# Keys and dca values of the third cross-attention computed ahead for all blocks and kept in DRAM

**Profiler page.** How to read it: one execution, slowest core, us unless ns; L and a number is a source line. 1 busy time by engine, 2 the same in 40 slices (tenths; PEclk the granted TensorE clock), 3 DMA queues, 4 the chain that set the end, 5 groups by cost and what they waited for, 6 DMA issues and landing times.

```text
span 2021.6 us, 44946 instructions
## 1 busy us (share of the span) xinstructions
PE 1912.5 (95%) x15558; PEld 1514.9 (75%) x15558; DVE 1643.8 (81%) x4453; ACT 1262.5 (62%) x3209; POOL 794.6 (39%) x1160
## 2 busy tenths in 40 slices
PE   5999999999999999998999889997999999999998
PEld 3777889899988888886998667895565566566656
DVE  7888989998889997786555669874888998898897
ACT  3878979788945454553664556864666656656652
POOL 7432030000011222232136777412877666657540
PEclk8999999999999999999999899998999999999999
DMA  9000420000053355332221101024767454555540
GB/s 314 2 3 3 159 99 2 2 2 2 2 173 122 125 185 177 108 123 93 92 79 43 33 28 43 2 100 162 228 217 224 135 166 155 189 163 182 164 146 24
DMA packets 223642, 215.82 MB, mean 107 GB/s; under 512 B 25934, under 2 KB 198120, under 8 KB 222392
## 3 DMA queue, kind: packets, MB, share of 16 engines
q1 hardware_dynamic: 197176, 129.29, 21.0%
q0 software_dynamic: 26240, 83.65, 11.6%
HBM read 115.85 MB, written 96.99 MB: 105 GB/s over the span
## 4 chain that ended last, share of the span: by engine, by line
PE 62%; DVE 13%; issue 7%; DMA 5%; POOL 5%; ACT 5%; SPq 4%; another core or an unknown queue 0%; DVEq 0%; ACTq 0%; POOLq 0%
PE pb L1157 5%; PE pb L1134 5%; PE pb L1106 5%; PE pb L1090 5%; PE pb L1008 3%; PE pb L1035 3%; PE pb L1149 3%; PE pb L1142 3%; SPq L872 2%; PE pb L1099 2%; PE pb L1324 2%; PE pb L1208 2%; PE pb L1217 1%; PE pb L1268 1%; PE pb L1045 1%
## 5 line engine op out<-in xcount | busy, mean ns | idle before, releaser
L2462 POOL TENSOR_SCALAR sm<-sm 128x1 f32<-128x1 f32 x128 | 34.2, 267 | 360.7 <-DVE sm L1749 359.9
L1516 ACT ACTIVATE areaB<-i128h,workB 128x128 f16<-128x128 f16 x512 | 156.6, 395 | 0.7
L2534 POOL DMA_DIRECT2D turn<-workA x64 | 37.4, 584 | 273.5 <-DVE workA L2046 273.3
L1677 ACT ACTIVATE workA<-pb,workA 128x128 f32<-128x128 f32 x256 | 113.8, 458 | 49.2 <-DVE workA L2343 45.3
L1090 PE MATMUL pb<-areaB 128*128 128x128 f32 x1024 | 123.3, 277 | 1.2 <-ACT workB L1506 1.2
L1324 PE MATMUL pb<-areaA,workA 128*128 128x256 f32 x512 | 121.3, 384 | 1.8 <-ACT workA L1668 1.7
L1134 PEld LDWEIGHTS pb<-xT,areaA 128*128 128x128 f32 x1024 | 119.2, 192 | 4.6 <-issue 4.1
L1134 PE MATMUL pb<-xT,areaA 128*128 128x128 f32 x1024 | 122.4, 276 | 0.0
L1543 ACT ACTIVATE workA<-workA 128x128 f32<-128x128 f32 x256 | 99.5, 393 | 36.0 <-DVE workA L2033 31.4
L1468 ACT ACTIVATE areaA<-pb 128x512 f32<-128x512 f32 x192 | 105.4, 606 | 24.0 <-PE pb L1008 23.3
L1106 PE MATMUL pb<-areaB,workB 128*128 128x256 f32 x512 | 115.8, 385 | 4.8 <-DVE workB L2010 4.8
(11 more groups left out here) (424 smaller groups left out, 5677.4 us busy)
## 6 DMA issues: line engine op xcount, KB each, us to landing
turn<-workA POOLq DMA_DIRECT2D x64, 256.0 KB
workA<-turn SPq DMA_DIRECT2D x256, 64.0 KB
turn3q<-workA POOLq DMA_DIRECT2D x64, 256.0 KB, 2.7
workB<-turn3q SPq DMA_DIRECT2D x256, 64.0 KB, 2.2
turn3k<-areaA POOLq DMA_DIRECT2D x64, 256.0 KB, 2.7
workA<-turn3k SPq DMA_DIRECT2D x256, 64.0 KB, 2.1
turn3p<-areaA POOLq DMA_DIRECT2D x64, 256.0 KB, 2.8
rows_in<-areaB SPq DMA_DIRECT2D x7, 2048.0 KB, 14.2
```

The costliest lines, as they stand in the source:

```text
L1516: m = eng.activation(u.far[:, g], i128h[:, :], ACT.Square, bias=u.at[b % 2][:, 8 * c + g:8 * c + g + 1])
L1677: m = eng.activation(u.P[i][:, h], p[:, h * 128:(h + 1) * 128], ACT.Exp, accum_out=u.den[i][:, h:h + 1], bias=u.nb[i][:, h:h + 1], scale=u ...
```

**Timings so far.**

- median of 3 runs: 2004.32 us (2004.18 to 2004.98)
- profiled execution: time, span: 2023.5 us, 2021.6 us
- mean granted TensorE clock in it: 0.983 of full
- TensorE matmul / weight load: 1912.5 / 1514.9 us (95% / 75%)
- VectorE, ScalarE, GpSimd: 1643.8, 1262.5, 794.6 us (81%, 62%, 39%)

**Computes.**

```python
y_dca, y_main = y[:, -16:, :], y[:, :-16, :]
kv_dca = (y_dca @ Wkv_dca + bkv_dca).reshape(b, 16, 2, H, HD)
k_dca, v_dca = _ln(kv_dca[:, :, 0], kn_dca_w, kn_dca_b), kv_dca[:, :, 1]
q = _ln((x @ Wq + bq).reshape(b, s1, H, HD), qn_w, qn_b)          # x is LN(x) here
k = _ln((y_main @ Wk + bk).reshape(b, s2, H, HD), kn_w, kn_b)
v = (y_main @ Wv + bv).reshape(b, s2, H, HD)
ctx = _attn(q, k, v) + _attn(q, k_dca, v_dca)      # softmax(q k^T / 4) v, per head
return ctx @ Wo + bo
# _ln(t) = (t - mean) * rsqrt(var + 1e-6) * w + b over the 16 channels of a head
```

**Patch.**

**A new stage 10** computes keys ahead, in 18 key blocks (`KEYS = NB + 2`). Key blocks 0 and 1 hold the 256 dca tokens of all sequences (8 sequences each), gathered by GpSimd in `4.init` into `u10.last`; their product is 512 columns wide and gives keys and values. Key blocks 2 to 17 are the contexts of sequences 0 to 15 with `wk` alone, 256 columns. Each has the steps `k`, `ka`, `kv`, `kc`, `kt`, which do what qk, na, nb, nc, tqk do for the key half, and `ks`, in which SyncE stores the transposed keys to `keys4` in DRAM (and the dca values to `vals4`). They stand among the expert tiles: in TensorE's order `10.k.0` is ahead of the first tile, `10.kt.0` and `10.kt.1` beside tile 12, `10.kt.2` after the transposes of tile 14, the last `10.kt` after the last tile. In SyncE's order `10.ks.0` follows the load of tile 12, `10.ks.1` and `10.ks.2` that of tile 16.

**The blocks of stage 4** keep q alone: qk two products instead of four, na, nb, nc of 256 columns and 16 variances, tqk four transposes and one eviction, vp one product and one eviction (main). SyncE loads the block's keys (`kl`) and the 16 rows of dca values (`vl`) from DRAM; `mx` waits for the first, `pv` for the second. The copy into `cd` in `4.lnB` is gone, and `wd` is the dca weight itself.

**Once.** The biases become three rows (`bq`, `bk`, `bd`), so `4.cw.2` has three centrings of 16 heads instead of one of 32; `4.cw.3` loses the two subtractions of `wd`. All of `4.cw` stands ahead of `3.rk.15` now. `4.init` stands ahead of `3.sc.12` to `3.sc.15`, GpSimd's last four scatters.

**Order.** All five strings are new. In the stages that the change doesn't touch otherwise, they differ in places too. In TensorE's, `5.h.8.1`, `5.h.9` and `5.xT.11` come after `4.out.15`; before they were ahead of it (with `5.h.9.1` after it in both).

The diff, without the strings of `ORDER`, the allocation of buffers and repeated forms:

```diff
+KEYS = NB + 2
+    10: (("k", 1, "T"), ("ka", 1, "AV"), ("kv", 1, "VG"), ("kc", 1, "V"), ("kt", 1, "TA"), ("ks", 1, "S")),
-    (4, "tqk"): lambda b, c: (("tq", 1), ("tk", 2)),
+    (4, "tqk"): lambda b, c: (("tq", 1),),
+    (10, "k"): lambda b, c: (("k", 7),),
+    (10, "kt"): lambda b, c: (("kt", 7),),
+        keys4 = nc.dram_tensor("turn_keys4", (NB, 128, 4, 128), F32).ap()
+        vals4 = nc.dram_tensor("turn_vals4", (NB * 16, 256), F32).ap()
...
+            def keys_out(b):                                     # SyncE
+                d.wait_ge(*freed(10, "kt", b))
+                kT = u10.kT[b % 2]
+                if b < 2:
+                    for t in range(4):
+                        eng.dma_start(keys4[8 * b:8 * b + 8, :, t, 112:128].rearrange("b p n -> p b n"),
+                                      kT[:, t].rearrange("p (b n) -> p b n", b=8)).then_inc(S["k_d"], 16)
+                    eng.dma_start(vals4[128 * b:128 * (b + 1)], u4.y[b]).then_inc(S["k_d"], 16)
+                else:
+                    eng.dma_start(keys4[b - 2][:, :, 0:112], kT[:, :, 0:112]).then_inc(S[f"hbm{b % 2}"], 16)
+            def keys_in(b):
+                d.wait_ge(S["k_d"], 160)
+                d.wait_ge(S[f"hbm{b % 2}"], 16 * (b // 2 + 2))
+                if b >= RQ:
+                    d.wait_ge(*full(*last_square(4, "st", b - RQ)))
+                eng.dma_start(u4.kT[b % RQ], keys4[b]).then_inc(S[f"row_in{b % RQ}"], 16)
+            def vals_in(b):
...
+                eng.dma_start(u4.vt[b % RV][112:128, :, 17:33],
+                              vals4[16 * b:16 * b + 16].rearrange("p (h e) -> p h e", e=16)).then_inc(S[f"hbm{2 + b % RV}"], 16)
...
@@ small_heads, TensorE: qk, vp, tqk
-                        eng.matmul(p[:, 256:512], cx, w.wk, start=True, stop=False)
-                        eng.matmul(p[:, 256:512], u.cd[b % 3], w.wd[:, 0:256], start=False,
-                                   stop=True).then_inc(full(s, "qk", b)[0], 1)
-                        eng.matmul(p[:, 0:256], cx, w.wv, start=True, stop=False)
-                        eng.matmul(p[:, 0:256], u.cd[b % 3], w.wd[:, 256:512], start=False,
-                                   stop=True).then_inc(full(s, "v", b)[0], 1)
+                    eng.matmul(p[:, 0:256], cx, w.wkv[:, 256:512] if s == 0 else w.wv, start=True,
+                               stop=True).then_inc(full(s, "v", b)[0], 1)
-                    for a, tag in ((0, "tq"), (1, "tk")):
+                    p = room(s, "tq", b)
+                            t.wait_ge(S[f"row_in{b % RQ}"], 64 * NB + 16 * (b // RQ + 1))
...
+            def early_keys(step, b):                             # TensorE
+                if step == "k":
+                    t.wait_ge(S["l2_cw"], 1)
+                    p = room(10, "k", b)
+                    if b < 2:
+                        t.wait_ge(S["l2_init"], 1)
+                        m = eng.matmul(p[:, :], u10.last[b], w4.wd, start=True, stop=True)
+                    else:
+                        m = eng.matmul(p[:, 0:256], ctxT[:, (b - 2) * 128:(b - 1) * 128], w4.wk, start=True, stop=True)
+                else:
+                    t.wait_ge(S["l2_y"], b + 1)
+                    p = room(10, "kt", b)
+                    for j in range(4):
+                        m = eng.transpose(p[:, j * 128:(j + 1) * 128], kp4[:, j * 128:(j + 1) * 128], ident)
...
@@ ScalarE
-                            eng.activation(dst[:, :, 0:112], src[:, :, 0:112], ACT.Identity, scale=w4.nwc[:, 1:2], bias=w4.nwc[:, 4:5])
-                            eng.activation(dst[:, :, 112:128], src[:, :, 112:128], ACT.Identity, scale=w4.nwc[:, 2:3],
-                                           bias=w4.nwc[:, 5:6]).then_inc(freed(4, "tk", b)[0], 1)
-                    for k in range(2):
-                        m = eng.activation(u.vt[b % RV][:, :, 17 * k:17 * k + 16], src, ACT.Copy, scale=side[k])
+                    eng.activation(u.vt[b % RV][:, :, 0:16], src, ACT.Copy, scale=in_main).then_inc(freed(4, "v", b)[0], 1)
+            def early_keys(step, b):
+                if step == "ka":                                 # square of the 256 columns
...
+                    a.wait_ge(*full(10, "kt", b))
+                    if b in (2, 3):
+                        a.wait_ge(S["k_d"], 160)
+                    elif b >= 4:
+                        a.wait_ge(S[f"hbm{b % 2}"], 16 * (b // 2))
@@ VectorE
-                    centre(w.bqk, 32)
+                    for ap in (w.bq, w.bk, w.bd):
+                        centre(ap, 16)
-                    eng.tensor_tensor(w.wd[:, 0:256], w.wd[:, 0:256], w.wk, ALU.subtract)
-                    eng.tensor_tensor(w.wd[:, 256:512], w.wd[:, 256:512], w.wv, ALU.subtract)
-                eng.tensor_tensor(y, bank(4, "qk", b)[:, :], w.bqk, ALU.add).then_inc(freed(4, "qk", b)[0], 1)
+                    v.wait_ge(S["k_d"], 160)                     # blocks 0 and 1 only
+                eng.tensor_tensor(y, bank(4, "qk", b)[:, 0:256], w.bq, ALU.add).then_inc(freed(4, "qk", b)[0], 1)
@@ GpSimd
+                    for k in range(2):
+                        eng.tensor_copy(u10.last[k]..., ctxT[...][:, 8 * k:8 * k + 8, 112:128])
-                eng.tensor_copy(u.cd[b % 3][:, 112:128], ctxT[:, b * 128 + 112:(b + 1) * 128]).then_inc(S["l2_cm"], 1)
-                eng.tensor_tensor(va, va, neghalf[:, 0:32], ALU.pow).then_inc(S["l2_rs"], 1)
+                eng.tensor_tensor(va, va, neghalf[:, 0:16], ALU.pow).then_inc(S["l2_rs"], 1)
```

More of the change, by code:

```diff
@@ L336, in program @@
         bank_free = [ctx.enter_context(nc.semaphore(f"bank_free{k}")) for k in range(8)]
-        x_in = [S[f"x_in{j}"] for j in range(4)]
+        x_in = [S[f"hbm{j}"] for j in range(4)]
         x_part = ((0, 2), (2, 6), (6, 11), (11, 16))
@@ L576, in program @@
         u4.kT = [carve(512).rearrange("p (k n) -> p k n", n=128) for _ in range(RQ)]
-        u4.cd = [carve(128) for _ in range(3)]
+        u10 = Bag()
+        u10.kp = [carve(512) for _ in range(2)]
+        u10.kT = [carve(512).rearrange("p (k n) -> p k n", n=128) for _ in range(2)]
+        u10.y = [carve(256) for _ in range(2)]
+        u10.sq = [carve(256).rearrange("p (h e) -> p h e", e=16) for _ in range(2)]
+        u10.last = [ap.rearrange("p h e -> p (h e)")[:, 0:128] for ap in u10.sq]
+        u10.va = [area[0][:, 4032 + 16 * k:4048 + 16 * k] for k in range(2)]
         w5, u5 = Bag(), Bag()
@@ L1904, in small_heads, with early_keys @@
                     add_out(s, b)
+            def early_keys(step, b):
+                u = u10
+                if step == "ka":
+                    v.wait_ge(S["l2_cw"], 1)
+                    v.wait_ge(*full(10, "k", b))
+                    if b < 2:
+                        eng.tensor_copy(u4.y[b], bank(10, "k", b)[:, 256:512])
+                    else:
+                        v.wait_ge(S["l2_sq"], b - 1)
+                        v.wait_ge(S["l2_y"], b - 1)
+                    eng.tensor_tensor(u.y[b % 2], bank(10, "k", b)[:, 0:256], w4.bd if b < 2 else w4.bk,
+                                      ALU.add).then_inc(freed(10, "k", b)[0], 1)
+                elif step == "kv":
+                    if b >= 2:
+                        v.wait_ge(S["l2_y"], b - 1)
+                    v.wait_ge(S["l2_sq"], b + 1)
+                    eng.tensor_reduce(u.va[b % 2], u.sq[b % 2], AX.X, ALU.add).then_inc(S["l2_var"], 1)
+                else:
+                    v.wait_ge(S["l2_init"], 1)
+                    v.wait_ge(S["l2_rs"], b + 1)
+                    if b >= 4:
+                        v.wait_ge(*full(10, "kt", b - 2))
+                    kp4 = u4.qp[b] if b < 2 else u.kp[b % 2]
+                    eng.tensor_tensor(kp4.rearrange("p (h e) -> p h e", e=32)[:, :, 0:16],
+                                      u.y[b % 2].rearrange("p (h e) -> p h e", e=16), bc(u.va[b % 2], 2, [128, 16, 16]),
+                                      ALU.mult).then_inc(S["l2_y"], 1)
             def peer(step, b, c):
@@ L2472, in small_heads @@
                     if s == 4:
[L2473 to L2474 removed]
+                        for k in range(2):
+                            eng.memset(u10.kp[k], 0.0)
                     for k in range(RV):
@@ L2487, in small_heads @@
                         ones = ones_sq[:, 0:16].unsqueeze(2)
+                        g.wait_ge(*ctx_here(0))
+                        g.wait_ge(*ctx_here(NB - 1))
+                        for k in range(2):
+                            eng.tensor_copy(u10.last[k].rearrange("p (b n) -> p b n", n=16),
+                                            ctxT[:, :].rearrange("p (b n) -> p b n", n=128)[:, 8 * k:8 * k + 8, 112:128])
                         for j in range(2):
```

284 lines of the change are left out of this document (155 added, 129 removed), and 4 rows, old and new, of tables (STEPS, TAKEN).

**Forecast.** TensorE's work and its waits were taken to bound the kernel (busy 95%, 62% of the chain). The terms summed to -12.0 us from the profiled 2023.5, scaled by 0.9905 to 1992 us; likeliest 1985 to 2000, range 1978 to 2014.

**Outcome.** The edit saved 1.3% of the run time.

The kernel after takes **1977.9 us** (median of 4 runs, 1976.2 to 1981.3) against 2004.3; the ratio is 0.9868, 95% interval 0.9854 to 0.9882.

A forecast was written before the change was run, and what follows sets the result against it.

The forecast's parts named there:

- D, the orders: Every stage's new order, also where nothing else changes: little to win or lose, 6 us either way allowed as width.
- TensorE's -27.6 us: Third attention: three products and four transposes removed from each of 16 blocks save TensorE 27.6 us.
- +2.5 not given back: Third attention from 1142 us on: leaning more on VectorE takes off a tenth of TensorE's gain, 2.5 us.
- Added to the expert stage, +16.5: Expert tiles: TensorE's added key products and transposes cost 16.5 us, all counted because it is packed there.
- +1 and +1: Expert tiles: 1 us for later evictions, 1 us for a tile's load queued behind the key stores.
- The start of the tiles, +3.5: First expert tile: VectorE's centring, now all ahead of the table, delays it by 3.5 us (0 to 5.4).
- Order behind 4.out.15, -2.9, hidden: End of third attention: ternary work moved behind its last output saves 2.9 us, hidden under 24 us of weight loads.
- Rival A: Third attention: other engines' evictions and latencies set its pace, so TensorE only waits longer; above 2008 us, chance 0.20.
- The start of the third attention, -6: First blocks of the third attention: shorter pows on the chain and narrower key work save 6 us.
- The transfers: Expert tiles: 64-byte key store pieces at 17 ns each stay hidden, with 1 us for a queued tile load.
- Rival B: Expert tiles: slow 64-byte key stores lose 12 to 17 us, leaving no change, 2004 to 2009 us; chance 0.08.
- Rival C: Third attention: GpSimd's pow was the pace, a further 10 to 15 us gained, 1979 to 1984 us; chance 0.14.

The follow-up runs named there:

- a_old_head: The kernel after with the old orders up to each engine's last step of stages 0 to 2: 1990.8 us.
- a_old_tail: The kernel after with the old orders behind each engine's last step of stage 4: 1987.5 us.
- a_old_ends: The kernel after with the old orders in stages 0 to 2 and behind each engine's last step of stage 4: 2002.9 us.
- b_new_ends: The kernel before with the new orders in stages 0 to 2 and behind its last step of stage 5, keys still made per block: 1985.5 us.
- before_again: The kernel before, unchanged, profiled a second time: span 2002.8 us, time 2004.6 us.
- a_pe_back: The kernel after with TensorE's removed third-attention work put back as work whose result isn't used: 1992.7 us.
- a_pow32: The kernel after with a pow of 32 columns instead of 16 in each block of stage 4, the second half unused: 2002.4 us.
- a_no_keys: The kernel after without stage 10, its blocks loading a weight matrix in place of keys and dca values: 1958.0 us.
- a_late_cw: The kernel after with VectorE's 4.cw.1 to 4.cw.3, its first key block steps and GpSimd's first pow moved behind the first tiles' first products: 1988.9 us.
- b_pow16: The kernel before with the pow of step nb over 16 columns instead of 32, keys left unscaled: 2002.9 us.
- b_tq_late: The kernel before with 6.tq.0 moved behind 7.mp.0.1 in ScalarE's order: 2002.0 us.
- b_out_early: The kernel before with five steps moved behind the third attention, in the orders of TensorE, ScalarE and VectorE: 2003.6 us.
- a_pow8: The kernel after with the pow of step nb in stage 4 over 8 of its 16 columns: 1975.4 us.

**Why the prediction was wrong.**

The direction was right; the step that failed is **D, the orders**: "I see little to win or lose; ... I allow 6 us either way, as width". Most of the 26 us are theirs: 12.9 and 9.6, from a_old_head and a_old_tail against after; 25 together in a_old_ends; 17.8 from the other side, in b_new_ends. The argument for it was TensorE's busy share, 97 to 99% in most stages. It does not hold where the gain lay: in before, the share was 89% over the first 300 us and 87% in the turn:

```profile
0.00:300.00 300.00, 266.36 (x3775) 211.57 (x3776) 247.90 (x763) 221.85 (x450) 104.62 (x195) 0.98 0.28 98
1349.80:1457.40 107.60, 93.12 (x648) 65.52 (x646) 73.55 (x159) 59.14 (x146) 55.42 (x94) 0.94 0.63 208
```

Part of this idle time was made up of single waits of 3 to 8 us. Apart from the load at the start, which after waits for as well (7.7 us), the two longest in these stretches had a slow clock behind them (0.93 over 250 to 300 us; 0.89 over 1380 to 1410 in before_again). One of them could be read ahead of the result, on the chain of before at 263 us, with the place of `2.mb.0` in the new string beside it.

Point by point, for the change itself, whose -12.0 us were measured as -4 (profiles), 0 (old orders elsewhere) and -8 (new ones elsewhere):

- *TensorE's -27.6 us, and +2.5 not given back.* From the first mx to `4.out.15` it is 25.2 us less in after than in before_again, as forecast ("some 25 us less"). But this number hangs on more than the cause that the forecast gave it: a_pe_back, which puts TensorE's work back and nothing else, costs 14.8, so its removal alone leaves 12.8 us ungiven in the place of 2.5. The other engines' work was narrowed with it, and a_pow32 shows that the stage needs that too (24.5 us). Rival A named the mechanism; it holds by half. That the stretch came out at 25 is in part luck.
- *Added to the expert stage, +16.5, with +1 and +1: 18.5.* a_no_keys measures 19.9. Right. The centring is not in that number, since a_no_keys keeps it.
- *The start of the tiles, +3.5.* It was 7.0, and the centring is at most 1.5 of it (a_late_cw). On the chain of after ahead of the first tile stand 0.9 us of centring and otherwise steps of the router and of the shared expert, whose order is new. TensorE is busy there for 24.7 against 21.5 us, with no more of the shared expert to do: some 0.9 us are the first key product, and the granted clock is 0.95 against 1.00. It is idle for 3.7 us more. Which step of the new order causes the delay wasn't tried. (The last piece, `4.cw.3`, stands behind `3.rk.15` in VectorE's string, not ahead of it as said above, and ahead of `3.tab`.)
- *Order behind 4.out.15, -2.9, hidden.* Not tried alone. TensorE's wait for the fourth attention's weights was 3.2 us in before_again and 0.4 in after, which agrees.
- *The start of the third attention, -6.* From 4.qk.0 to the first mx it is 17.1 us in before_again (17.0 in the first profile) and 9.4 in after, 7.7 less. The number looks right, but the term was no gain of its own. TensorE was busy for 16.1 of those 17.1 us, with the shared expert and the products of blocks 0 to 2, and is busy for 8.3 us less in after: by the costs of the earlier trace rows, some 3.9 us are removed work that the -27.6 already holds, and some 4.4 us are the shared expert's, now done earlier. The pow stood on the chain of before, but TensorE was idle for only 1.0 us ahead of the first mx in before_again. The clock of 0.75 that I read in the 32 us behind it is 0.89 in the second profile: part of it belonged to the execution and not to the kernel.
- *The sum.* With nothing for the start and 7.0 for the tiles, the forecast's own terms give -2.5 us, near the -4 of the profiles.
- *The transfers.* Rival B is out: 3.2 us to landing. I had counted 14 key stores of 512 pieces; there are 16, and their pieces are of 448 bytes (112 keys). The rule of the Trainium skill (DMA: Bandwidth & Descriptors, Specifications) on transfers under 512 bytes would slow these stores; no wait in the trace ends with them, so it did not show in the time, and whether it holds for them no run shows.
- *Rival C.* The time came out below 1985, where it had put it, and for another reason. (Its own 1979 to 1984 was added up wrongly: 1992 less 10 to 15 is 1977 to 1982.) The pow is not the pace of the kernel before (b_pow16: 0.4 us, at most 4). The kernel after still rests on its narrowing (a_pow32: 24.5 us).

Open: which of the steps in the turn to the fourth attention give its 9 us. b_tq_late and b_out_early moved the ones that the longest wait pointed at, and the time stayed. Open too: the last 4 us of the order of stages 0 to 2, and what of the change's 0 to 8 us is the new order of stages 3 to 5, since no run has the early keys without it.

**What to carry to other kernels.**

A new order is a change of its own: where all the strings are new, take the long single waits of the old trace, in the stages that the change doesn't touch too, and look up in the new order where the step that caused each has gone. A step that waits for a late load belongs behind everything in its queue that others need soon. And price removed work of the busiest engine by an experiment that puts it back as unused work: here putting back 27.6 us cost 14.8, at a stage where that engine was busy for 94% of the time. A long wait is a place to try, no more: one of the two tried here paid, the other did not.

**What the runs showed of the hardware.**

A wait of TensorE costs more than its length. Behind the 5.0 us at 265 us the granted clock averaged 0.93 over 50 us; in a_pow32, whose waits add 17 us of idle time to the stage, it was 0.91 over 236 us and the same work (2560 instructions recorded, 2561 in after) took 11.6 us more busy time. In a_late_cw it was 0.95 over the 170 us of the tiles, and their work took 159.4 us of busy time against 152.6 at 0.99. In the turn, 0.95 with 14.3 us idle, 1.00 with 6.6.

GpSimd's pow goes by columns: 1.19 us for 4, 1.70 for 8 (a_pow8), 2.96 for 16 and 5.49 for 32. And two executions of one kernel differed by 17 us in one stage, with the clock at 0.75 and 0.89 over 32 us near its start: a stage's share should be read from two profiles before much is built on it.
